# The last image rows are stored one stage later, and one square root moves between two copies

## The diff under test

Two edits, no other line differs. The eight stores of the last group's columns 10 to 13 are no longer issued by SyncE at the end of the image stage: the store loop becomes a function, `store_rows`, that the text stage's SyncE calls after its twelve loads. And ScalarE's root of columns 0 to 9 comes after the copy for column 12, not before it; the copy for column 13 still follows the root.

```diff
+def store_rows(sp, h0, keep, g, lo, hi):
+
+    for b in BORDER:
+        row = (g * GB + b) * LP + 1
+        sp.dma_start(h0[row:row + NIMG, :].rearrange("(h w) d -> h (w d)", w=GRID)[:, lo * HR:hi * HR],
+                     keep["yg"][g % NY][b:GP_ROWS:GB, lo:hi, :].rearrange("r w d -> r (w d)")
+                     ).then_inc(keep["y_out"][min(g, 1)], 16)
...
             for g in range(NGRP):
-                for lo, hi in ((0, GRID),) if g + 1 < NGRP else ((0, CUT), (CUT, GRID)):
-                    sp.wait_ge(row_done, GRID * g + hi)
-                    for b in BORDER:
-                        row = (g * GB + b) * LP + 1
-                        sp.dma_start(h0[row:row + NIMG, :].rearrange("(h w) d -> h (w d)", w=GRID)[:, lo * HR:hi * HR],
-                                     yg[g % NY][b:R:GB, lo:hi, :].rearrange("r w d -> r (w d)")
-                                     ).then_inc(y_out[min(g, 1)], 16)
+                hi = GRID if g + 1 < NGRP else CUT
+                sp.wait_ge(row_done, GRID * g + hi)
+                store_rows(sp, h0, keep, g, 0, hi)
...
                 steps(g, EARLY, GRID // 2 - 1)
-                if g + 1 == NGRP:
-                    root_y(g, 0, CUT)
                 for j in range(2):
                     take(g * GRID + GRID - 2 + j, j)
+                    if g + 1 == NGRP and j == 0:
+                        root_y(g, 0, CUT)
...
                 sp.dma_start(wout_row[:, n, :], io["L0_attn_W_out"][n * HD:(n + 1) * HD, :]).then_inc(p_in, 16)
+            store_rows(sp, dr["h0"], keep, NGRP - 1, CUT, GRID)
             hv = dr["h0"].rearrange("(b t) d -> t b d", t=LP)
```

## What the kernel has to compute

```python
h = image_tokens(x, ...)      # 16x16 patches -> layer norm -> @ W_proj -> layer norm -> + position; class row in front
h = concatenate([h, text_tokens(x_txt, itok, ...)], axis=1)   # table lookups, running sums, layer norm, two-layer MLP
h = h + mixer(layernorm(h), ...)          # rms norm, W_in, causal conv, state-space scan, W_out
h = h + experts(layernorm(h), ...)        # top-1 of 8 experts, two-layer MLP each
```

## Where the time went without the edit

| what | us |
|---|---|
| median of three runs | 1399.47 (1394.68, 1399.47, 1400.88) |
| the profiled execution | 1397.25, its span 1395.5 |
| busy in the span: TensorE | 1165.6 (84%) |
| VectorE | 808.4 (58%) |
| ScalarE | 690.4 (49%) |
| GpSimd | 389.3 (28%) |
| last store of image rows issued by SyncE | ends at 246.75 |
| first instruction of the text stage | 247.57 |
| first instruction of the next stage | 347.18 |

### Its profile

How to read it: one execution, slowest core, us unless ns; L and a number is a source line. 1 busy time by engine, 2 the same in 40 slices (tenths; PEclk the granted TensorE clock), 3 DMA queues, 4 the chain that set the end, 5 groups by cost and what they waited for, 6 DMA issues and landing times. The chain is left out here.

```text
span 1395.5 us, 38297 instructions
## 1 busy us (share of the span) xinstructions
PE 1165.6 (84%) x11847; PEld 1099.6 (79%) x11847; DVE 808.4 (58%) x2553; ACT 690.4 (49%) x1544; POOL 389.3 (28%) x358
## 2 busy tenths in 40 slices
PE   0398993466579999999999679996699999999998
PEld 0398993244469898898898479985699999999998
DVE  0777977774752633633635547877456565655564
ACT  2265661255662332332233246654477777777775
POOL 6877000000200300300202105546233323333333
PEclk9999997576689998998999989998799999999999
DMA  8866412003510422322334489993111111111110
GB/s 186 183 99 146 105 36 66 26 0 99 233 26 2 105 67 79 79 82 72 71 96 100 122 252 293 304 286 100 54 47 43 46 41 44 46 45 43 45 43 24
DMA packets 166427, 133.83 MB, mean 96 GB/s; under 512 B 77989, under 2 KB 155932, under 8 KB 164704
## 3 DMA queue, kind: packets, MB, share of 16 engines
q1 hardware_dynamic: 152352, 112.22, 30.1%
q0 software_dynamic: 10384, 17.49, 4.0%
q10 hardware_dynamic: 3600, 3.01, 0.8%
HBM read 89.97 MB, written 43.53 MB: 96 GB/s over the span
## 5 line engine op out<-in xcount | busy, mean ns | idle before, releaser
L2126 POOL DMA_INDIRECT out_dram<-ob,oi x89 | 126.8, 1425 | 285.1 <-DVE ob L2180 279.9
L2236 PE MATMUL ph<-zt,wc 64*128 64x128 f32 x3204 | 197.8, 275 | 3.4 <-issue 1.6
L2236 PEld LDWEIGHTS ph<-zt,wc 64*128 64x128 f32 x3204 | 192.2, 189 | 6.8 <-issue 5.3
L2228 PE MATMUL py<-w2c,ht 64*128 64x192 f32 x2136 | 194.1, 327 | 1.1 <-DVE yb L2178 1.1
L1493 PE MATMUL pa<-wi,xn 96*85 (+3 forms) x2048 | 187.1, 247 | 2.9 <-POOL mc L1345 2.9
L1493 PEld LDWEIGHTS pa<-wi,xn 96*85 96x85 f32 (+1 forms) x2048 | 181.7, 156 | 4.1 <-POOL mc L1345 3.2
L2151 ACT ACTIVATE ht<-ph,bc 128x128 f32<-128x128 f32 x534 | 156.9, 371 | 48.5 <-PE ph L2236 48.5
L2228 PEld LDWEIGHTS py<-w2c,ht 64*128 64x128 f32 x2136 | 172.7, 187 | 1.5 <-issue 1.3
L1356 POOL TENSOR_TENSOR bd<-rr,mc 128x656 f32<-128x656 f32 x48 | 61.6, 1284 | 309.2 <-PE pb L1511 188.3
L1367 DVE COPY x<-pa 85x384 f32<-85x384 f32 x100 | 55.4, 554 | 147.2 <-PE pa L1493 147.2
L336 PE MATMUL ps_y<-wg,xt 128*112 128x192 f32 x672 | 123.0, 335 | 14.7 <-DVE yg L426 10.6
(11 more groups left out here) (318 smaller groups left out, 1964.9 us busy)
## 6 DMA issues: line engine op xcount, KB each, us to landing
y<-yd SPq DMA_DIRECT2D x41, 384.0 KB, 5.0
gp<-kd SPq DMA_DIRECT2D x48, 246.0 KB, 2.8
xg<-in_x SPq DMA_DIRECT2D x16, 588.0 KB
xr<-xs SPq DMA_DIRECT2D x89, 98.0 KB, 1.9
yd<-yt SPq DMA_DIRECT2D x56, 144.0 KB, 1.9
hb<-h SPq DMA_DIRECT2D x41, 192.0 KB, 5.9
yd<-yt SPq DMA_DIRECT2D x40, 192.0 KB, 2.1
xg<-in_x SPq DMA_DIRECT2D x48, 112.0 KB
```

What stands on the lines that cost most here:

```text
L2126: pool.indirect_dma_start(out, bass.IndirectOffsetOnAxis(ap=oi[j][:, 0:1], axis=0), ob[j][:], None, bounds_check=bound, oob_is_err=False). ...
L2228: m = pe.matmul(py[h][:], ht[j][r, k, :], w2c[j % 2][r, k, :], start=(k == 0), stop=(k == FC - 1))
L2236: return pe.matmul(ph[c % 4][:, c // 4, :], wc[j][r, f:f + 128], zt[j][r, part, :], start=start, stop=stop, skip_group_check=True)
```

## Forecast, written ahead of the run

SyncE's issuing of stores, not data, was taken to end the image stage. Eight issues and the root's move, 6.46 + 1.25 = 7.71 us, off a base of 1398.07 gave 1390.4 us, range 1384.5 to 1397.0.

## Timing with the edit

The edit saved 0.57% of the run time.

The changed kernel takes 1388.43 us, the kernel before 1396.39 us (medians of ten runs each, side by side): ratio 0.9943, 95% interval 0.9925 to 0.9962, so 8.0 us less (5.3 to 10.5). The profiled execution took 1383.82 us, the shortest of its ten, and its span is 13.4 us shorter than that of the kernel before. The rest is spread: 0.7 ahead of it, 0.8 in the text stage, 0.2 in the mixer, 1.6 in the output projection and routing (183.7 to 182.1 us), 1.5 in the experts. Other kernels' executions spread as widely there, so I don't count it to the change.

What follows compares the result with a forecast made beforehand.

Steps and rivals of the forecast that it cites:

- part two: Image stage's end: root between the last two copies starts column 12's projection 0.62 us sooner; gain 1.25 us, bounds 0.1 to 2.26.
- the eight issues: Image stage's end: SyncE issues eight stores fewer before the barrier, 0.807 us each, 6.46 us saved.
- SyncE's 0.82 us: Barrier into text stage: SyncE's last issue to first load stays 0.82 us; SyncE arrives last, VectorE 0.80 us before it.
- The addition at nothing: Text stage: the eight stores behind SyncE's twelve loads cost 0 us, with 63 us of cover; upper bound 6.46.
- No code to be fetched at the barrier: Barrier into text stage: a short stop brings no code fetch on the path, 0 us; one fetch would cost about 1.
- the clock falls at the same moment: Column 12's projection: TensorE's clock halves at about 220.25 us as before, so VectorE's take starts 1.25 us sooner.
- the third case: Column 12's projection: TensorE's clock doesn't fall, so VectorE's take starts 2.26 us sooner.
- (2): Text stage draws a worse clock: 16 us lost at most, 10 if part stays hidden, 1400.4 us; chance 0.06.
- (3): Text stage's last 23.7 us get the full clock: 9.2 us less at most, 7 likelier, 1383.4 us; chance 0.10.
- (1): Root's move gives next to nothing, 0.1 us, because TensorE's clock falls earlier: 1391.5 us; chance 0.14.
- (4): Barrier ending the image stage is held by something else, such as one to three code fetches: 1391.3 to 1393.3 us; chance 0.06.
- (5): Text stage starts sooner but a later stage gives the gain back: 1398 us; chance 0.04.

Runs made afterwards that it cites:

- e1: Changed kernel with the root put back before both copies, so only the eight stores are moved; 1392.6 against 1399.75 us, ratio 0.9957.
- e4: Kernel before with the last four columns stored in two halves, the same bytes in eight more stores; 1404.55 against 1399.75 us, ratio 1.0043.
- e3: Changed kernel with the last group's first eight stores also moved to the text stage, behind the loads; 1390.69 against 1399.75 us, ratio 0.9943.
- e5: Changed kernel with the eight moved stores ahead of the text stage's twelve loads, not behind them; one run, 1387.89 us.
- e9: Kernel before with eight extra matmuls (fills) on TensorE between its last turn and the projection of column 12; one run, 1399.66 us.
- e10: Changed kernel with eight extra matmuls (fills) on TensorE before the projection of column 12; 1395.67 against 1399.47 us, ratio 0.9985.
- e8: The changed kernel once more, unaltered, beside the kernel before; 1389.38 against 1396.27 us, ratio 0.9947.
- e11: Changed kernel with all sixteen last stores in the text stage and eight extra matmuls (fills) before column 12's projection; 1394.53 us, ratio 0.9973.
- e12: Changed kernel with all sixteen stores moved, eight extra matmuls (fills) and ten more behind TensorE's last projection; 1388.77 against 1398.71 us, ratio 0.9936.

## Looking back

### Why the prediction was right

- **Base and sum.** 7.71 us were forecast, 8.0 measured (5.3 to 10.5). That interval holds every case of part two (a sum of 6.56 to 8.72 us), so the time tests the eight issues and not the 1.25 us; that the two numbers lie so close is partly luck. The base of 1398.07 was 1.7 us above the ten-run median.
- **The eight issues, 6.46 us.** Right, and shown by experiment: 6.45 in the change, 6.44 in e1, +6.46 in e4.
- **SyncE's 0.82 us to the barrier's other side and the order of arrival.** Right: 0.81 us, VectorE's wait 1.65 us for 1.6; e3 shows VectorE next, with 0.40 us of waiting.
- **The addition at nothing.** Right: no TensorE wait at the loads, even in e5.
- **No code to be fetched at the barrier.** Right for the barrier: VectorE's wait there is 1.65 us where SyncE comes last (the changed kernel, e1) and 0.40 where VectorE does (e3), and no code packet moved between 237.5 and 238.4 us in the changed kernel. The trace agrees with the 0 I took. It doesn't contradict the Trainium skill ("Runtime: NRT & Kernel Launch", Instruction fetch mechanics), which has a fetch only where a branch's target isn't loaded yet: no run here shows whether it was.
- **Part two, 1.25 us.** The mechanism is right: the projection is released by VectorE, 0.14 us after its take where I had 0.05. The order alone is worth 0.56 us at a clock of 1.00 (e9 and e10) where I had 0.62. The step "the clock falls at the same moment" did not hold. The profiled execution drew the third case, no fall: 2.05 us for the 2.26 there. With the same order the clock fell at 217.2 us in e5, 218.5 in e3, 219.6 in e8 and, after the projections, at 226.8 in the changed kernel. The moment is a draw, and the trace agrees in this with the Trainium skill ("TensorE: Matmul & The Clock Gate", Part 1: The HAM clock gate), by which one kernel shows different numbers of slow matmuls from run to run. Five traces with the root moved and no fills show waits of 1.05, 2.61, 1.05, 2.73 and 3.03 us (mean 2.09), three with it in the old place 3.10, 3.28 and 2.44 (mean 2.94). The means differ by 0.85 us, within my bounds of 0.1 and 2.26, but waits of one order spread over 2 us: so few traces don't show that difference, nor whether the shorter idle time (3.55 for 4.08 us) makes the fall rarer.
- **Rivals.** (2) and (3), a worse or better clock in the text stage, did not come: 98.8 to 100.2 us in every kernel. (1), next to nothing from part two, is what e5 drew (3.03 us of waiting for 3.10), and e3 came near it (2.73). (4) falls by the waits at the barrier, (5) by the later stages, which without fills are as long as before (mixer 396.0 to 396.6 us, experts 410.1 to 414.0).

### What to carry to other kernels

When a stage ends with an engine that only issues transfers, count its issues: eight stores of 14 rows cost 6.46 us, with 43.3 KB in each or half of that, and they were free in the next stage, behind its loads and, in one trace, ahead of them. An instruction that waits should stand behind those that don't; here it fed TensorE, and what came of it, 0.1 to 2.1 us, hung mostly on the clock. Read a small gain from a fixed point in the trace, not from the time, and look at the later stages before believing a loss.

### What was not expected

Eight fills in the image stage made the mixer 3 to 4 us longer, 300 us later. TensorE has five stops there for three, and the two that are new last 1.9 and 2.2 us in e11. Ten more fills, 40 instructions ahead of the same code, took them away. Each new stop comes two matmuls behind one of the long stops that every kernel has:

```profile
534.37 0.79 PE L1547 MATMUL pa<-gp,x 85*128 85x128 f32 x2 [2.71 <-issue]
537.05 6.56 PE L1547 MATMUL pa<-gp,x 85*128 85x128 f32 x30 [1.89 <-issue]
```

The pages of these kernels count the same 45 and 46 code packets on the two code queues with and without the stops, but the DMA view of a short window says more. From 534.4 to 537.1 us in e11 nothing moves but code, one packet on each queue (packets, MB, share):

```profile
q8 instruction: 1, 0.02, 2.2%
q14 instruction: 1, 0.01, 1.0%
```

So TensorE may be waiting for code to be fetched. That is not shown: in e12 the same two packets move from 534.5 to 537.2 us, and TensorE goes on. What it waits for stays open. So does the rest of what e10 and e11 lost: the experts took 415.2 and 414.9 us there, just above the other kernels (410.1 to 414.0), in one trace each.
